# An adaLN block on one core: three loads as blocks of their own in DRAM, and five pieces of work put elsewhere in their queues

## The diff under test

Seven things are changed. In DRAM, each half of the first two modulation arrays (`load_piece`), each of the first two parts of Wq (`load_part`) and the rest of its first array are now one contiguous block; they were column ranges of wider rows. The first two reciprocal deviations are computed for tiles 0 to 2 and tile 3 (they were 0 and 1, then 2 and 3), and TensorE turns tile 2 ahead of the first piece. `gate_cols(0)` stands on VectorE behind `sig_q(12)` (it stood ahead of `sig_q(11)`), `gate_transpose(0)` on TensorE behind `query(12)` (behind `query(11)`), and `gate_row(0)` on ScalarE ahead of `exp_q(13)` (ahead of `exp_q(12)`). In output step 3 the split of the first routed tile (`hw_hi(0)`, `hw_lo(0)`) stands ahead of `ln2_tile(2)` and ahead of `stats`. At the end `hw_transpose(6)`, `hw_hi(6)`, `hw_lo(6)` and `lora(6)` stand earlier, `hw_transpose(7)` stands between the third and the last quarter of `ffn(7, 0)`, and tile 6 leaves its bank by two copies of ScalarE and one product of GpSimd, no longer by two products of VectorE.

```diff
--- before.py
+++ after.py
@@ -242,6 +242,7 @@
         hwT_done, hwh_ready, hwl_ready, l_done = sem("hwT_done"), sem("hwh_ready"), sem("hwl_ready"), sem("l_done")
         fg_ready, res_ready, out_ready, out_in = sem("fg_ready"), sem("res_ready"), sem("out_ready"), sem("out_in")
         tail_in, pre_mul, pre_ready = sem("tail_in"), sem("pre_mul"), sem("pre_ready")
+        raw_out, gated_out = sem("raw_out"), sem("gated_out")
         block = ctx.enter_context(nc.Block())
 
         item = {name: i for i, name in enumerate(ITEMS)}
@@ -302,18 +303,22 @@
                     dst = dst[:, 0:2 * FW].rearrange("p (k n) -> p k n", k=2)[:, :, 0:FW - 1]
                     src = fw_d[:, 2 * i:2 * i + 2, :]
                 if name == "wq0":
-                    dst, src = dst[:, 2 * KC * D:SLOT], src[:, 2 * KC * D:SLOT]
+                    dst, src = dst[:, 2 * KC * D:SLOT], block_of(src, slice(2 * KC * D, SLOT))
                 sp.dma_start(dst, src).then_inc(ring_in[n % RING], 16)
 
+            def block_of(src, cols):
+
+                return src.rearrange("p n -> (p n)")[P * cols.start:P * cols.stop].rearrange("(p n) -> p n", p=P)
+
             def load_piece(j):
 
                 cols = slice((j % 2) * 2 * HID, (j % 2 + 1) * 2 * HID)
-                sp.dma_start(ring[:, j // 2, cols], wmod_d[j // 2][:, cols]).then_inc(piece_in[j], 16)
+                sp.dma_start(ring[:, j // 2, cols], block_of(wmod_d[j // 2], cols)).then_inc(piece_in[j], 16)
 
             def load_part(i):
 
                 cols = slice(KC * D * i, KC * D * (i + 1))
-                sp.dma_start(ring[:, slot("wq0"), cols], wq_d[0][:, cols]).then_inc(part_in[i], 16)
+                sp.dma_start(ring[:, slot("wq0"), cols], block_of(wq_d[0], cols)).then_inc(part_in[i], 16)
 
             for t in range(TPB):
                 sp.dma_start(x_sb[:, t, :], x_d[t]).then_inc(x_in[t], 16)
@@ -368,11 +373,13 @@
             for t in range(TILES - 1):
                 if t < TPB:
                     sp.wait_ge(res_ready, t + 1)
+                elif t == TILES - 2:
+                    sp.wait_ge(gated_out, 1)
                 else:
                     sp.wait_ge(out_ready, 2 * (t - TPB) + 2)
                 sp.dma_start(out_d[t], x_sb[:, t, :]).then_inc(out_in, 16)
             for half, cols in enumerate((slice(0, FH), slice(FH, HID))):
-                sp.wait_ge(out_ready, 2 * (TPB - 1) + half + 1)
+                sp.wait_ge(out_ready, 2 * (TPB - 2) + half + 1)
                 sp.dma_start(out_d[TILES - 1][:, cols], x_sb[:, TILES - 1, cols]).then_inc(out_in, 16)
             sp.wait_ge(out_in, 16 * (TILES + 1))
 
@@ -409,12 +416,12 @@
 
             def shift1(t):
 
-                pool.wait_ge(rstd_ready, min(t // 2 + 1, 3))
+                pool.wait_ge(rstd_ready, 3)
                 pool.tensor_scalar(rs[:, 0, 2, t:t + 1], mv[:, 0, t, 0:1], -1.0, rs[:, 0, 1, t:t + 1], ALU.mult,
                                    ALU.mult).then_inc(shift1_ready, 1)
 
-            rstd(0, 0, 0, 2)
-            rstd(1, 0, 2, TPB)
+            rstd(0, 0, 0, 3)
+            rstd(1, 0, 3, TPB)
 
             def part(i, h):
 
@@ -564,6 +571,9 @@
                         pool.tensor_scalar(xb(t)[:, HID:FW], fbias[:, HID:FW], 1.0, 1.0, ALU.mult, ALU.mult).then_inc(tail_in, 1)
                 if s >= TPB:
                     preset(s)
+            pool.wait_ge(raw_out, 2)
+            pool.wait_ge(hw_ready, TILES)
+            pool.tensor_tensor(x_sb[:, TILES - 2, :], et[:, 1, :], gates[:, 1, 1, :], ALU.mult).then_inc(gated_out, 1)
 
 
         @block.scalar
@@ -686,6 +696,14 @@
                 if t >= 2:
                     act.wait_ge(l_done, t - 1)
                 act.activation(hwT[:, t % 2, 0, :], ps_mod[:, 0:P], ACT.Copy).then_inc(hwh_ready, 1)
+
+            def ffn_copy(t):
+
+                act.wait_ge(l_done, t + 1)
+                act.wait_ge(res_ready, TPB)
+                for half, cols in enumerate((slice(0, FH), slice(FH, HID))):
+                    act.activation(et[:, 1, cols], ffn_bank(t)[half][:, 0:cols.stop - cols.start],
+                                   ACT.Copy).then_inc(raw_out, 1)
 
             def bias_init(t):
 
@@ -745,7 +763,7 @@
                     r_rows(0)
                 for h in WO_STEPS.get(u, ()):
                     wo_hi(h)
-                if u == 12:
+                if u == 13:
                     gate_row(0)
                 exp_q(u)
                 if u == 3:
@@ -769,12 +787,14 @@
                     q_hi(4 * s + 2)
                 if s >= 4:
                     bias_init(s - 2)
+                if s == 3:
+                    hw_hi(0)
                 if s >= 1:
                     ln2_tile(s - 1)
                 if s == 1:
                     bias_init(0)
                     bias_init(1)
-                if s >= 3:
+                if s >= 4:
                     hw_hi(s - 3)
                 if s == TILES - 1:
                     bias_init(TILES - 2)
@@ -786,8 +806,9 @@
             route_exp(TILES - 2)
             bias_init(TILES - 1)
             hw_hi(TILES - 3)
+            hw_hi(TILES - 2)
             route_exp(TILES - 1)
-            hw_hi(TILES - 2)
+            ffn_copy(TILES - 2)
             hw_hi(TILES - 1)
 
 
@@ -819,7 +840,7 @@
             def apply(t):
                 if t in (4, 5):
                     dve.wait_ge(t_done, t - 3)
-                dve.wait_ge(rstd_ready, min(t // 2 + 1, 3))
+                dve.wait_ge(rstd_ready, 1 if t < 3 else 2 if t == 3 else 3)
                 dve.tensor_scalar(ln_tile(t), x_sb[:, t, :], mv[:, 0, t, 0:1], rs[:, 0, 1, t:t + 1],
                                   ALU.subtract, ALU.mult).then_inc(hn_ready, 1)
 
@@ -986,8 +1007,6 @@
                     gate_part(n)
                 if u == 10:
                     oneh_table()
-                if u == 11:
-                    gate_cols(0)
                 if u == 3:
                     apply(4)
                     apply(5)
@@ -1002,6 +1021,8 @@
                 if 12 <= u:
                     q_lo(2 * (u - 12))
                 sig_q(u)
+                if u == 12:
+                    gate_cols(0)
                 if u == 0:
                     x_stats(6, 7)
                 if u == 4:
@@ -1060,7 +1081,7 @@
                 dve.wait_ge(hwh_ready, t + 1)
                 dve.tensor_tensor(hwT[:, t % 2, 1, :], ps_mod[:, 0:P], hwT[:, t % 2, 0, :].bitcast(F32), ALU.subtract).then_inc(hwl_ready, 1)
 
-            def ffn_out(t):
+            def ffn_out(t, halves=(0, 1)):
 
                 b = t // TPB
                 dst = et[:, 1, :] if t < TPB else x_sb[:, t, :]
@@ -1071,7 +1092,8 @@
                     dve.wait_ge(res_ready, t)
                 if t >= TPB:
                     dve.wait_ge(pre_mul, t - TPB + 1)
-                for half, cols in enumerate((slice(0, FH), slice(FH, HID))):
+                for half in halves:
+                    cols = (slice(0, FH), slice(FH, HID))[half]
                     n = cols.stop - cols.start
                     if t == TILES - 1:
                         dve.wait_ge(l_done, TILES + half)
@@ -1080,13 +1102,15 @@
 
             for s in range(TILES):
                 attn_out(s)
+                if s == 3:
+                    hw_lo(0)
                 stats(TILES + s, 1, s)
                 if s == 0:
                     recip_cols()
                     gate_cols(1)
                 if s == TILES - 1:
                     ln2_lo(s - 1)
-                if s >= 3:
+                if s >= 4:
                     hw_lo(s - 3)
                 if 1 <= s < TILES - 1:
                     ln2_lo(s - 1)
@@ -1109,11 +1133,11 @@
             route_weights(TILES - 2)
             hw_lo(TILES - 3)
             route_max(TILES - 1)
+            hw_lo(TILES - 2)
             route_weights(TILES - 1)
-            hw_lo(TILES - 2)
-            ffn_out(TILES - 3)
+            ffn_out(TILES - 3, (0,))
             hw_lo(TILES - 1)
-            ffn_out(TILES - 2)
+            ffn_out(TILES - 3, (1,))
             ffn_out(TILES - 1)
 
 
@@ -1293,7 +1317,7 @@
                 if heads[-1] == HEADS - 1:
                     ins.then_inc(o_done, 1)
 
-            def ffn(t, half):
+            def ffn(t, half, ks=range(KC)):
 
                 if half == 1:
                     pe.wait_ge(lo_ready, TILES + t + 1)
@@ -1303,12 +1327,13 @@
                 dst = ffn_bank(t)[half][:, 0:FH]
                 cols = slice(half * FH, (half + 1) * FH)
                 pe.wait_ge(bias_set, 2 * t + 2 - half)
-                for k in range(KC):
+                for k in ks:
                     pe.matmul(dst, h2[:, t % 2, 0, k, :], fhi[:, k, cols], start=False, stop=False, skip_group_check=True)
                     pe.matmul(dst, h2[:, t % 2, 0, k, :], flo(k)[:, cols], start=False, stop=False, skip_group_check=True)
                     ins = pe.matmul(dst, h2[:, t % 2, 1, k, :], fhi[:, k, cols], start=False, stop=(k == KC - 1),
```

(16 more changed lines are left out.)

## The computation

```python
mod = (silu(c) @ wmod).reshape(2, 6, 1, 512)     # sa, ca, ga, sb, cb, gb
ga, gb = sign(ga) * max(|ga|, 0.25), sign(gb) * max(|gb|, 0.25)
h = layernorm(x) * (1 + ca) + sa                 # x: 2 x 512 x 512
q = elu(h @ Wq.T + bq) + 1                       # only every 4th head is used: 8 heads of 128
r = (q @ M) / (q @ z + 1e-6)                     # by head
x = x + ga * (repeat(r, 4) @ Wo.T)
h = layernorm(x) * (1 + cb) + sb
base = h @ base_W.T + base_b
p = top_8(softmax(h @ router_W.T + router_b))    # 15 routes onto 8 experts
x = x + gb * (base + 2 * ((h @ A) * weights(p)) @ B)
```

## Baseline

| what | value |
|---|---|
| time, median of 3 runs | 170.41 us (170.34 to 170.65) |
| the profiled execution: time, span | 169.77 us, 167.9 us |
| TensorE matmul busy | 158.8 us, 95% of the span |
| VectorE, ScalarE, GpSimd busy | 115.8, 89.3, 111.7 us |
| granted clock of TensorE | 1.0 |
| TensorE in the chain that ended last | 65% |
| DMA in the first ten slices of 4.2 us each | 171 275 377 407 417 424 407 297 215 207 GB/s |

### Profiler output for the unedited kernel

How to read it: one execution, slowest core, us unless ns; L and a number is a source line. 1 busy time by engine, 2 the same in 40 slices (tenths; PEclk the granted TensorE clock), 3 DMA queues, 4 the chain that set the end, 5 groups by cost and what they waited for, 6 DMA issues and landing times.

```text
span 167.9 us, 2538 instructions
## 1 busy us (share of the span) xinstructions
PE 158.8 (95%) x848; PEld 126.7 (75%) x848; DVE 115.8 (69%) x270; ACT 89.3 (53%) x190; POOL 111.7 (67%) x135
## 2 busy tenths in 40 slices
PE   6789999999999799999999999989999999999992
PEld 2355588878487486688488898978988989899982
DVE  3756587594839973977066796986776567767763
ACT  3214676898968675965204963352543516337520
POOL 2677889969952999999993298969253382538000
PEclk9999999999999999999999999999999999999999
DMA  5899999999999999463002950000101010000105
GB/s 171 275 377 407 417 424 407 297 215 207 211 213 205 304 241 366 155 213 127 4 4 66 422 203 6 0 0 2 66 15 49 0 62 4 29 34 0 62 4 187
DMA packets 7812, 27.08 MB, mean 161 GB/s; under 512 B 1628, under 2 KB 1904, under 8 KB 5880
## 3 DMA queue, kind: packets, MB, share of 16 engines
q1 hardware_dynamic: 6648, 20.63, 32.6%
q0 software_dynamic: 864, 6.29, 18.3%
q10 hardware_dynamic: 288, 0.01, 0.1%
HBM read 24.78 MB, written 2.14 MB: 160 GB/s over the span
## 4 chain that ended last, share of the span: by engine, by line
PE 65%; DVE 17%; DMA 8%; ACT 2%; issue 2%; POOL 2%; SPq 1%; DVEq 0%; ACTq 0%
PE bank L1218 22%; PE bank L1291 17%; DMA ring<-wq_dram 4%; DVE sig L939 4%; PE bank L1309 4%; PE bank L1307 4%; PE bank L1308 4%; PE bank L1270 3%; PE bank L1328 3%; DMA ring<-rscr 3%; PE bank L1232 2%; PE bank L1197 1%; DVE stat L815 1%; DVE x_sb L1031 1%; DVE bank L1029 1%
## 5 line engine op out<-in xcount | busy, mean ns | idle before, releaser
L1218 PE MATMUL bank<-HT,WQ 128*128 128x512 f32 x192 | 48.0, 398 | 0.9 <-POOL WQ L427 0.4
L1218 PEld LDWEIGHTS bank<-HT,WQ 128*128 128x128 f32 x192 | 35.0, 188 | 11.8 <-issue 3.7
L606 ACT ACTIVATE bank<-bank,mods 128x128 f32<-128x128 f32 (+1 forms) x39 | 17.0, 484 | 18.4 <-PE bank L1197 18.0
L1291 PE MATMUL bank<-MW_hi,ql 128*128 128x512 f32 x64 | 25.0, 391 | 0.0
L1307 PE MATMUL bank<-WQ,HT 128*128 128x328 f32 x64 | 21.2, 331 | 0.0
L1309 PE MATMUL bank<-WQ,HT 128*128 128x328 f32 x64 | 20.0, 313 | 0.0
L909 DVE SCALAR_TENSOR_TENSOR sig<-bank,bqs,et 128x512 f32<-128x512 f32 x16 | 11.9, 747 | 11.4 <-ACT et L651 11.2
L649 ACT ACTIVATE et<-bank,bqs 128x512 f32<-128x512 f32 x16 | 10.9, 684 | 8.4 <-PE bank L1218 8.1
L400 POOL TENSOR_SCALAR rs<-mv 128x1 f32<-128x1 f32 (+2 forms) x11 | 2.3, 210 | 19.3 <-DVE mv L817 19.1
L1308 PE MATMUL bank<-HT 128*128 128x328 f32 x48 | 15.0, 312 | 0.0
L624 ACT ACTIVATE hn<-x_sb,rs 128x512 f32<-128x512 f32 x8 | 6.5, 814 | 15.2 <-POOL rs L407 15.2
(11 more groups left out here) (173 smaller groups left out, 374.2 us busy)
## 6 DMA issues: line engine op xcount, KB each, us to landing
wosum<-wo_dram POOLq DMA_DIRECT2D x6, 1024.0 KB, 10.0
ring<-wmod_dram SPq DMA_DIRECT2D x4, 1024.0 KB, 11.4
x_sb<-x_dram SPq DMA_DIRECT2D x8, 256.0 KB, 7.4
ring<-wmod_dram SPq DMA_DIRECT2D x4, 512.0 KB, 8.6
wosum<-wo_dram SPq DMA_DIRECT2D x2, 1024.0 KB, 11.6
ring<-rscr SPq DMA_DIRECT2D x2, 1024.0 KB, 5.6
out_dram<-x_sb SPq DMA_DIRECT2D x7, 256.0 KB, 2.0
ring<-fw_dram SPq DMA_DIRECT2D x2, 655.0 KB, 8.4
```

What stands on the lines that cost most here:

```text
L606: return act.activation(dst, src, ACT.Identity, bias=shift, scale=scale)
L1218: ins = pe.matmul(q_bank(u)[:, :], WQ[:, w, h, k, :], HT[:, b, half, k, :], start=(half == 0 and k == 0 and w == 0), stop=(half == 1 and k ...
L1291: ins = pe.matmul(o_bank(t)[:, :], lhs, MW[w][:, h, :], start=(h == 0 and a == 0 and w == 0), stop=(h == HEADS - 1 and a == 1))
```

## Measured

Run time went up by 2.0%.

| | before | with the change |
|---|---|---|
| time, median | 170.38 us (169.36 to 170.65, 4 runs) | 173.72 us (172.93 to 174.17, 4 runs) |
| ratio, 95% interval | | 1.0202 (1.0146 to 1.0258) |
| profiled execution: time, span | 169.77, 167.9 us | 172.93, 171.1 us |
| TensorE matmul busy | 158.8 us | 160.4 us |
| granted clock of TensorE | 1.0 | 0.989 (0.980 in the other three runs) |

The kernel became 3.3 us slower, outside the range that was given (169.9 to 172.3 us).

A forecast was written before the change was run, and what follows sets the result against it. The prediction took TensorE to bound the kernel, busy for 158.8 of 167.9 us at a granted clock of 1.0. Its terms: 170.41 + 2.1 - 0.5 - 0.5 - 0.3 = 171.2 us, range 169.9 to 172.3.

The forecast's parts named there:

- the low clock: Clock of TensorE: the forecast took a granted clock of 1.0 and had no term for a lower one.
- this place costs 1.6 to 2.4 us net; I take 2.1: Gate transpose behind query 12: a TensorE wait of 2.9 to 3.5 us, less about 1.3 us given back; 2.1 us taken.
- The round of unit 12: Behind query 12: TensorE waits through ScalarE's two activations and VectorE's sigma, 60.12 to 62.26 us in the old timeline.
- The gain of 1.3 us at unit 11: Old place of the gate columns: moving them away gives back about 1.3 us.
- The columns: VectorE's gate columns behind the sigma of unit 12: TensorE waits 0.7 to 1.3 us more for them.
- a wait of TensorE is paid in full: Whole kernel: as TensorE bounds it, each wait added costs its full length and each one removed is gained in full.
- the wait of the first low-rank part: First routed tile: its low part comes ahead of the statistics, which removes a 0.5 us TensorE wait.
- The gains elsewhere: Away from the gate transpose: gains of 0.5 us at the first routed tile, 0.5 at the start, 0.3 at the end.
- The start: TensorE's 1.4 us wait for the first modulation piece: contiguous blocks and earlier tile 2 give 0.2 to 0.8 us, 0.5 taken.
- The end: Last products on VectorE: two of four, 1.50 us in a row, leave it; 0.3 us gain taken.

## Looking back

### Why the prediction was wrong

**The main cause.** The gate transpose was put on TensorE behind query 12, while VectorE makes its columns only behind the sigma of query 12, so TensorE stands still for 4.7 us, and then works for some microseconds at half its clock. The kernel went from 170.38 to 173.72 us. With only the three gate pieces put back where they were, the changed kernel took 168.53 us, 0.9913 of the kernel before; with only those three pieces moved in the kernel before, it took 174.88 us, 1.029 of it. The direction was forecast, and so was the wait, with its place and its cause; its size was too low, and the low clock behind it was not foreseen.

**The step that failed: "this place costs 1.6 to 2.4 us net; I take 2.1".** This is the term for the new place of the gate transpose: a wait of 2.9 to 3.5 us, less the 1.3 us that is gained at unit 11 (which makes 1.6 to 2.2; the 2.4 doesn't follow). It costs 4.8 us: that much did the kernel before lose with the three gate pieces alone moved. The parts add up to it: 4.7 us of wait, less 1.3, and 1.3 to 1.6 us for the clock. Three sub-steps were short:

- The low clock was left out. The prediction took the granted clock of 1.0 in the profile before as given, though the change made an idle stretch that the profile before doesn't have. The clock fell to half about 4 us into the wait, and query 13 took 3.71 us in place of 2.9. With the wait filled by 18 useless matmuls the clock stayed at 1.0, and the ratio fell from 1.0202 to 1.0107: 1.6 us, by intervals that overlap a little. The traces of these two kernels give 1.25 us between the start of the transpose and the end of query 13. The Trainium skill, "TensorE: Matmul & The Clock Gate", Part 1, says that the half rate is the idle state of the array's clock and that activity releases it. The traces agree: 1.0 with matmuls in the gap, 0.50 without.
- The round of unit 12 was read from the old timeline, where ScalarE had finished two splits of the summed Wo (57.86 to 59.02 us) before query 12 ended at 60.08. Moving the columns lets query 12 end at 57.45 us, but the sum of Wo lands only 0.5 us earlier (57.33 us), so ScalarE is held in those splits for the first 0.94 us of the wait. This is not a cost that could be taken out by itself. The last column ended at 62.11 us in the changed kernel, at 61.97 us with the wait filled, where the exponential happened to start 0.80 us sooner, and at 62.77 us with the exponential put ahead of the splits: in the last two the columns met more of GpSimd's work instead. The gain of 1.3 us at unit 11, which was counted, was right, and helped to bring this about.
- The columns were given 0.7 to 1.3 us, though they had taken 1.37 us in the old place (54.29 to 55.66 us, with the hop to TensorE), and took 1.7 us. Each is an operation on 128x8 elements that takes 0.16 or 0.17 us if it starts while GpSimd is between two operations; started beside a GpSimd operation on whole tiles it takes 0.5 to 1.2 us and ends within 0.05 us of that operation's end. When the exponential was put ahead of the Wo splits, the columns took 3.0 us, the wait grew to 5.1 us and the time was 174.83 us. The Trainium skill, "SBUF — State Buffer", section "SBUF: two separate sides", says that VectorE and GpSimd share one pair of ports, which an instruction of either holds to its end while the other blocks, if VectorE's has two inputs in SBUF or runs in a mode that uses both ports. The ends measured here fit that: in the changed kernel 61.34 and 61.91 us on VectorE, 61.31 and 61.89 us on GpSimd. The second and third of the three operations have two such inputs; whether the first ran in such a mode no run shows. No run took GpSimd's work away there, but the same three operations for the second gate, which in the changed kernel meet only GpSimd operations on 128x1 elements (91.70 to 92.27 us), take 0.17 us each.

**Right, nearly: a wait of TensorE is paid in full.** The kernel with the wait filled and the one with the gate pieces put back lie 3.3 us apart, where the wait of 4.7 us less the 1.3 us given back makes 3.4. In the trace of the changed kernel the delay against the kernel before is 3.59 us behind query 13, 2.84 us at the projection of tile 4 and 3.2 us at the end. Of the 0.75 us that went in between, 0.5 us is the wait of the first low-rank part, which is no longer there.

**The gains elsewhere, forecast at 1.3 us, sum to about that:** 1.5 us (0.7 to 2.2) by the kernel with the gate pieces put back. That the sum fits is in part luck, as its parts came out otherwise:

- The start was given 0.5 us; the first query comes 1.34 us earlier in the trace. With the blocks in DRAM alone it came 0.85 us earlier in the trace, but 0.75 us earlier as well in a kernel that had neither the blocks nor the new order at the start; and the time with the blocks alone, 0.9992 of the kernel before (0.9964 to 1.0021), shows no gain of that size. How much of the start is the blocks, the order or the single execution stays open.
- The 0.5 us wait of the first low-rank part is gone in the changed kernel's trace, as forecast. It is gone as well in the trace of the blocks alone, and is 0.3 us with the gate pieces alone moved, though both have the old order there; so it is no sure gain of the reordering.
- The end was given 0.3 us and gained nothing. From the last turn of a normed tile to the end it takes 13.9 us before and 14.1 us after, and 14.1 us too with the gate pieces put back. Four products of VectorE in a row took 1.50 us before; two are left, and they wait for TensorE:

```profile
166.06 0.27 PE L1344 MATMUL bank<-ident,rfull 128*128 128x128 f32 x1
...
166.67 0.29 DVE L1082 TENSOR_TENSOR rrow<-bank,rrow 128x128 fp32r<-128x128 f32 x1 [0.69 <-ACT rrow L698]
...
167.02 0.42 PE L1353 MATMUL bank<-lb_hi,rrow 128*128 128x328 f32 x1 [0.24 <-DVE rrow L1082]
...
167.87 0.76 DVE L1100 TENSOR_TENSOR x_sb<-bank,gate_rep 128x328 f32<-128x328 f32 x2 [0.65 <-PE bank L1353]
```

  The last routed tile is turned at 166.06 us, split until 166.96, and only then multiplied; the low-rank part of tile 6, which filled this gap before (162.9 to 163.9 us), now comes earlier, so only the last quarter of a feed-forward product stands here, and TensorE waits 0.24 us. The work was moved from one gap to another.

### What to carry to other kernels

When an instruction moves in one engine's queue, follow what it needs back to the engine it now stands on: if its input is made from the result of the instruction right ahead of it, the full round through the other engines is a wait, and no busy share shows that beforehand. Price that wait with the queues as they will be, not as they were, since an earlier finish can run into a transfer that did not come forward with it; and where TensorE will be idle for several microseconds, add the work behind it at half clock. Small VectorE operations are priced by what GpSimd does beside them.

### What the runs showed of the hardware

- TensorE's granted clock went from 1.0 to 0.50 after 4.0 us of idleness in the profiled execution of the changed kernel, after 2.0 us with the gate pieces alone moved and after 3.6 us with the exponential ahead of the splits. It stayed there for 3.4 us in the first and 6.8 us in the other two, though the engine worked again after 4.7, 4.7 and 5.1 us; with matmuls 0.227 us apart in the gap it never fell.
- VectorE's operations on 128x8 elements took 0.16 or 0.17 us when they started between two operations of GpSimd or beside one on 128x1 elements, and 0.5 to 1.21 us when they started beside one on 128x512 or 128x1024 elements; then they ended within 0.05 us of its end.
- Four loads of 512 KB each took 8.5 and 8.6 us from issue to landing, by their median, in the two traces where they read half of wider rows in DRAM, and 6.4 to 7.2 us in the five where each is one block there. The matmuls on the first of them started at 8.39 and 9.02 us without the blocks and at 7.86 to 8.35 us with them, so the first use gained less surely than the median load.
